# Opening order, load grouping, VectorE splits and half-width stack reads in a two-attention decoder layer with experts

## The diff under test

ScalarE's queue issues the first x before anything else; SyncE's queue issues the query weight, all biases in one transfer, and the other weights, each with a semaphore of its own, and TensorE waits for a weight where it first uses it. The six layer norm rows, two output biases and the router bias arrive in one broadcast of 1 MB; the rows of ones of the cross stack are memset in a smaller VectorE tile and spread by a DMA. For the first sequence's four self splits VectorE makes the parts and SyncE issues the stores. Every restack is two transfers of four heads each, with a semaphore each, and a unit waits for its half. The second constants and the residual's bias move behind the first unit; the first sequence's first layer norm is scaled on VectorE. The planner's start times and costs change with this, so the order of work changes too.

```diff
+def on_vector_split(b, s):
+
+    return b == 0 and s < 4
+
+
+def on_vector(b, kind):
+
+    return (b, kind) in ((0, 0), (B - 1, 1))
...
     def begin(self):
-        for ev in (("load_x", 0), ("load_ctx", 0), ("load_res", 0), ("constants",), ("more_constants",), ("add_bias", 0)):
+        for ev in (("load_x", 0), ("constants",), ("load_ctx", 0), ("load_res", 0)):
             self.order.append(ev)
-        self.done["load_x", 0], self.done["load_ctx", 0], self.done["load_res", 0] = 12000.0, 16000.0, 18000.0
-        self.free["pe"] = 12000.0
-        self.free["act"] = self.free["dve"] = 13000.0
+        self.done["load_x", 0], self.done["load_ctx", 0], self.done["load_res", 0] = 6000.0, 14000.0, 16000.0
+        self.free["pe"] = self.free["act"] = self.free["dve"] = 6000.0
         self.begun = False
...
             self.a_job(1716, 1400, ready, self.parts_free[i] or 0.0)
-            done = self.use("pool", self.a_slots[-1] + self.HOP, 5100)
+            if on_vector_split(*ev[1:]):
+                done = self.use("dve", self.a_slots[-1] + self.HOP, 1800) + 1200
+            else:
+                done = self.use("pool", self.a_slots[-1] + self.HOP, 5100)
             d["split",] = 0
...
+            if (n, kt) == (0, QT - 1):
+                self.order += [("more_constants",), ("add_bias", 0)]
...
-        ln_gb = sb("ln_gb", [P, 6, D])
+        rows_b = sb("rows_b", [P, 8 * D + E])
+        ln_gb = rows_b[:, 0:6 * D].rearrange("p (i n) -> p i n", i=6)
+        out_b = rows_b[:, 6 * D:8 * D].rearrange("p (i n) -> p i n", i=2)
+        router_b = rows_b[:, 8 * D:8 * D + E]
...
-        first_in = sem("first_in")
-        const_in = sem("const_in")
+        weight_in = {n: sem("in_" + n) for n in ("sa_wq", "sa_wk", "sa_wv", "sa_wo", "ca_wq", "ca_wk", "ca_wv", "ca_wo", "router_w")}
+        biases_in, rows_b_in = sem("biases_in"), sem("rows_b_in")
         const_made = sem("const_made")
         const_cast = sem("const_cast")
+        xt_first, ident_cast, ones_made, ones_in, warmed_up = sem("xt_first"), sem("ident_cast"), sem("ones_made"), sem("ones_in"), sem("warmed_up")
...
+        ONES = 2048
+        ones_wide = probs[1][0:PARTS, :, :].rearrange("p j t -> p (j t)")[:, 0:ONES // 2].bitcast(BF16)
...
-        CASTS = 8
+        CASTS = 4
         PER_STORE = 16 * len(Q_RUNS)
+
+        def stored(no):
+
+            if no < 4:
+                return part_first[no % 2], PER_STORE * (no // 2 + 1)
+            return part_out[no % 2], PER_STORE * (no // 2 - 1)
 
 
         @block.sync
         def _(sp):
-            for n in ("sa_wq", "sa_wk", "sa_wv"):
-                sp.dma_start(w[n][:, :, :], a[n].rearrange("(c p) n -> p c n", p=P)).then_inc(first_in, 16)
-            with nc.allow_non_contiguous_dma(reason="six columns of 256 numbers"):
-                for n, t in bias.items():
-                    sp.dma_start(t[:, :], a[n].rearrange("(c p) -> p c", p=P)).then_inc(first_in, 16)
-            for n in ("ca_wk", "ca_wv", "sa_wo", "ca_wq", "ca_wo"):
-                sp.dma_start(w[n][:, :, :], a[n].rearrange("(c p) n -> p c n", p=P)).then_inc(const_in, 16)
-            sp.dma_start(router_w[:, :, :], a["router_w"].rearrange("(c p) n -> p c n", p=P)).then_inc(const_in, 16)
-            for i, n in enumerate(("sa_bo", "ca_bo")):
-                sp.dma_start(out_b[:, i, :], a[n].rearrange("(o n) -> o n", o=1).to_broadcast([P, D])).then_inc(const_in, 16)
-            for i, n in enumerate(("ln1_g", "ln1_b", "ln2_g", "ln2_b", "ln3_g", "ln3_b")):
-                sp.dma_start(ln_gb[:, i, :], a[n].rearrange("(o n) -> o n", o=1).to_broadcast([P, D])).then_inc(const_in, 16)
-            sp.dma_start(router_b[:, :], a["router_b"].rearrange("(o n) -> o n", o=1).to_broadcast([P, E])).then_inc(const_in, 16)
+            sp.dma_start(w["sa_wq"][:, :, :], a["sa_wq"].rearrange("(c p) n -> p c n", p=P)).then_inc(weight_in["sa_wq"], 16)
+            sp.dma_start(biases[:, :], a["biases"]).then_inc(biases_in, 16)
+            for n in ("sa_wk", "sa_wv", "ca_wk", "ca_wv"):
+                sp.dma_start(w[n][:, :, :], a[n].rearrange("(c p) n -> p c n", p=P)).then_inc(weight_in[n], 16)
+
+            sp.wait_ge(ones_made, 1)
+            sp.dma_start(k_stack[1][KR:KM, :, :].rearrange("p h t -> p (h t)").rearrange("p (c t) -> p c t", t=ONES),
+                         ones_wide[:, :].unsqueeze(1).to_broadcast([PARTS, H * SE // ONES, ONES])).then_inc(ones_in, 16)
+            sp.dma_start(rows_b[:, :], a["rows"].to_broadcast([P, 8 * D + E])).then_inc(rows_b_in, 16)
+            for n in ("sa_wo", "ca_wq", "ca_wo", "router_w"):
+                target = router_w if n == "router_w" else w[n]
+                sp.dma_start(target[:, :, :], a[n].rearrange("(c p) n -> p c n", p=P)).then_inc(weight_in[n], 16)
 
             for ev in ORDER:
                 k = ev[0]
-                if k == "restack":
+                if k == "split" and on_vector_split(*ev[1:]):
+                    b, s = ev[1:]
+                    no = NO.split[ev]
+                    sp.wait_ge(split_done, no + 1)
+                    for g0, groups, j0, step in split_target(s)[3]:
+                        src = parts[no % 2][:, j0:j0 + (groups if step else 1), :]
+                        if not step:
+                            src = src.to_broadcast([P, groups, S])
+                        sp.dma_start(parts_dram[s, g0:g0 + groups].rearrange("g p t -> p g t"), src).then_inc(part_first[no % 2], 16)
+                elif k == "restack":
                     b, s = ev[1:]
                     no = NO.split["split", b, s]
                     stack, h0, t0, runs = split_target(s)
-
-                    if b:
-                        sp.wait_ge(pv_done, NO.last_pv(b - 1, 0 if s < 4 else 1, (h0 + 7) // G) + 1)
-                    sp.wait_ge(part_out[no % 2], PER_STORE * (no // 2 + 1))
-                    sp.dma_start(stack[0:KR, h0:h0 + 8, t0:t0 + S], parts_dram[s].rearrange("g (r h) t -> (g r) h t", h=8)).then_inc(stack_in[s], 16)
...
+                    sp.wait_ge(*stored(no))
+                    for i in range(2):
+                        h = h0 + G * i
+
+                        if b:
+                            sp.wait_ge(pv_done, NO.last_pv(b - 1, 0 if s < 4 else 1, h // G) + 1)
+                        sp.dma_start(stack[0:KR, h:h + G, t0:t0 + S],
+                                     parts_dram[s].rearrange("g (r h) t -> (g r) h t", h=8)[:, G * i:G * (i + 1), :]).then_inc(stack_in[s][i], 16)
...
                 elif k == "more_constants":
-                    pool.wait_ge(const_made, 12)
-                    nc.gpsimd.memset(ones_rows(k_stack[1]), ONE_PAIR).then_inc(const_made, 1)
-                    pool.wait_ge(const_made, 13)
-                    nc.gpsimd.memset(v_ext[1][:, :, :, HD:HD + 1], 1.0).then_inc(const_made, 1)
-                    nc.gpsimd.memset(v_ext[1][:, :, :, HD + 1:], 0.0).then_inc(const_made, 1)
-                    pool.wait_ge(const_in, 16 * N_LOADS)
-                elif k == "split":
+                    pool.wait_ge(rows_b_in, 16)
...
+                    pool.wait_ge(split_done, no)
...
-            pe.wait_ge(first_in, 16 * FIRST_LOADS)
+
+            def x_there(b):
+                if b:
+                    pe.wait_ge(xt_in, 16 * b)
+                else:
+                    pe.wait_ge(xt_first, 16)
...
                     if s < 4:
-                        pe.wait_ge(xt_in, 16 * (b + 1))
+                        x_there(b)
                     elif s < 8:
                         pe.wait_ge(ctx_in, 16 * (b + 1))
-                        if b == 0:
-                            pe.wait_ge(const_in, 16 * N_LOADS)
                     else:
                         pe.wait_ge(a_free, NO.a["norm_turn", b, 0] + DC)
+                    if b == 0:
+                        pe.wait_ge(weight_in[wname], 16)
...
                         for s in stacks_of(kind, u):
-                            pe.wait_ge(stack_in[s], 16 * (b + 1))
+                            pe.wait_ge(stack_in[s][u % 2], 16 * (b + 1))
                         if kind == 0 and n == 0:
                             pe.wait_ge(const_made, 12)
-                            pe.wait_ge(const_cast, 1)
...
+                            pe.wait_ge(ident_cast, 1)
...
-                            pe.wait_ge(const_cast, 4)
+                            pe.wait_ge(ones_made, 6)
                         elif kind and b == 0 and u == 0:
-                            pe.wait_ge(const_made, 15)
...
-                    if b == 0 and kind == 0:
-                        pe.wait_ge(const_in, 16 * N_LOADS)
+                    if b == 0:
+                        pe.wait_ge(weight_in["ca_wo" if kind else "sa_wo"], 16)
...
-            sc.wait_ge(first_in, 16 * FIRST_LOADS)
+            sc.dma_start(xt[:, :, :], xt_d[:, :, 0:S]).then_inc(xt_first, 16)
+            sc.wait_ge(biases_in, 16)
+
+            nc.scalar.activation(warm[:, :], biases[:, 0:1], ACT.Exp).then_inc(warmed_up, 1)
...
```

(117 more changed lines are left out.)

## The program it belongs to

```python
def _attn(q_in, k_in, v_in, wq, bq, wk, bk, wv, bv, wo, bo, causal):
    Q = (q_in @ wq + bq).reshape(Bq, Sq, H, HD)
    Kp = (k_in @ wk + bk).reshape(Bq, Sk, H, HD)
    V = (v_in @ wv + bv).reshape(Bq, Sk, H, HD)
    scores = jnp.einsum('bqhd,bkhd->bhqk', Q, Kp) / jnp.sqrt(jnp.float32(HD))
    if causal:
        scores = jnp.where(mask, scores, -jnp.inf)
    a = jax.nn.softmax(scores, axis=-1)
    o = jnp.einsum('bhqk,bkhd->bqhd', a, V).reshape(Bq, Sq, Dm)
    return o @ wo + bo
...
x = _layernorm(x + _attn(x, x, x, ..., True), ln1_g, ln1_b)
x = _layernorm(x + _attn(x, encoder_output, encoder_output, ..., False), ln2_g, ln2_b)
x = _layernorm(x + _moe(x, router_w, router_b, e_w1, e_b1, e_w2, e_b2), ln3_g, ln3_b)
```

## Baseline

| what | value |
|---|---|
| time, median of 3 runs | 1214.7 us (1212.97 to 1214.93) |
| profiled execution, its own time | 1213.69 us |
| its span in the profile | 1211.9 us |
| PE (TensorE matmul) busy | 1021.5 us, 84% of the span |
| DVE (VectorE) busy | 580.7 us, 48% |
| ACT (ScalarE) busy | 580.7 us, 48% |
| POOL (GpSimd) busy | 393.4 us, 32% |
| mean granted clock of TensorE | 0.929 of full speed |

### Profiler output for the unedited kernel

The page is one execution under the profiler, slowest core; times in us unless marked ns, Lnnn a source line. Parts: engine busy times, 40 slices in busy tenths (PEclk is TensorE's granted clock), DMA queues, the critical chain, the costliest instruction groups (busy, mean ns, idle before and its releaser), DMA issues. The chain is left out here.

```text
span 1211.9 us, 18739 instructions
## 1 busy us (share of the span) xinstructions
PE 1021.5 (84%) x6222; PEld 578.6 (48%) x6223; DVE 580.7 (48%) x927; ACT 580.7 (48%) x1172; POOL 393.4 (32%) x518
## 2 busy tenths in 40 slices
PE   3789879789899899899899999975359999999920
PEld 1444534333334544334433243310249999999920
DVE  2144442677676465676758677830402112121157
ACT  1245445167566456566566656654123334443322
POOL 5877486472000286000273302052111111111123
PEclk8889999899999999899999999987669999999965
DMA  6795444421500621300822302011121323134041
GB/s 174 233 261 168 140 123 145 133 81 44 131 2 20 173 96 54 80 2 1 247 88 53 102 17 63 1 67 40 51 90 43 105 90 109 51 114 149 32 147 69
DMA packets 61147, 114.83 MB, mean 95 GB/s; under 512 B 9120, under 2 KB 44704, under 8 KB 58656
## 3 DMA queue, kind: packets, MB, share of 16 engines
q1 hardware_dynamic: 44352, 64.86, 19.7%
q0 software_dynamic: 15104, 48.80, 11.6%
q10 hardware_dynamic: 1632, 0.39, 0.1%
HBM read 70.08 MB, written 43.56 MB: 94 GB/s over the span
## 5 line engine op out<-in xcount | busy, mean ns | idle before, releaser
L1098 DVE TENSOR_REDUCE max_q<-v_slot 128x1 f32<-128x1024 f32 (+3 forms) x352 | 398.7, 1171 | 157.5 <-PE v_slot L918 80.4
L1047 ACT ACTIVATE probs<-a_bank 128x512 f32<-128x512 f32 (+1 forms) x688 | 362.2, 591 | 216.7 <-PE a_bank L945 137.1
L945 PE MATMUL a_bank<-q_stack_cross,k_stack_cross 99*128 99x512 bf16 x512 | 168.3, 391 | 31.9 <-issue 11.4
L918 PE MATMUL v_slot<-k_stack_cross,q_stack_cross 96*128 96x512 bf16 x512 | 151.9, 384 | 9.8 <-DVE max_q L1098 6.9
L1415 ACT ACTIVATE hidden<-a_bank,b 128x128 f32<-128x128 f32 x216 | 79.4, 368 | 163.6 <-PE a_bank L1379 149.9
L960 PE MATMUL o_bank<-probs,v_cross 128*32 128x512 f32 x1024 | 139.9, 619 | 4.7 <-ACT probs L1047 1.4
L1387 PE MATMUL v_slot<-stack_or_weights,hidden 128*128 128x256 f32 x576 | 130.3, 379 | 0.0
L945 PEld LDWEIGHTS a_bank<-q_stack_cross,k_stack_cross 99*128 99x128 bf16 x512 | 46.7, 98 | 161.2 <-ACT probs L1047 88.0
L810 POOL CAST max_p<-max_q 128x16 bf16<-128x16 f32 x32 | 6.5, 202 | 334.7 <-DVE max_q L1098 334.7
L1344 POOL DMA_INDIRECT token_out<-y_row,to_i x36 | 34.5, 957 | 242.0 <-DVE y_row L1505 242.0
L1387 PEld LDWEIGHTS v_slot<-stack_or_weights,hidden 128*128 128x128 f32 x576 | 106.6, 190 | 13.0
(11 more groups left out here) (205 smaller groups left out, 1183.9 us busy)
## 6 DMA issues: line engine op xcount, KB each, us to landing
stack_or_weights<-in_e_w SPq DMA_DIRECT2D x16, 1024.0 KB, 7.8
parts_scratch<-parts POOLq DMA_DIRECT2D x40, 384.0 KB, 3.1
stack_or_weights<-parts_scratch SPq DMA_DIRECT2D x16, 768.0 KB, 7.3
k_stack_cross<-parts_scratch SPq DMA_DIRECT2D x16, 768.0 KB, 8.0
parts_scratch<-parts POOLq DMA_DIRECT2D x40, 256.0 KB, 3.2
q_stack_cross<-parts_scratch SPq DMA_DIRECT2D x8, 768.0 KB, 11.1
parts_scratch<-parts POOLq DMA_DIRECT2D x40, 128.0 KB, 2.8
x_slots<-slots_in SPq DMA_DIRECT2D x38, 129.0 KB
```

What stands on the lines that cost most here:

```text
L918: last = nc.tensor.matmul(slot[:, half * S:(half + 1) * S], lhs, k_stack[1][0:KR, G * u + j, half * S:(half + 1) * S], start=True, stop=True)
L945: last = nc.tensor.matmul(bank[:, i * cols:(i + 1) * cols], lhs, q_stack[kind][0:KM, G * u + j, q0:S], start=True, stop=bool(kind))
L1047: nc.scalar.activation(probs[tile % 2][:, js[0]:js[-1] + 1, q0:S], a_bank[at % AS][:, 0:len(js) * (S - q0)].rearrange("p (j t) -> p j t", ...
L1098: nc.vector.tensor_reduce(most, rows, X, ALU.max, negate=True).then_inc(v_free, 1)
```

## Timing with the edit

The kernel now needs 0.98% more time.

The changed kernel took 1224.55 us (median of 10 runs, 1218.82 to 1229.09) against 1213.62 us before (10 runs): ratio 1.0098, 95% interval 1.0073 to 1.0123. It is about 11 us slower. The profiled execution took 1225.92 us, its span is 1224.2 us.

A forecast was written before the change was run, and what follows sets the result against it. The prediction took TensorE as busiest overall (84% of the span), the opening as bound by loads and the split, store, restack chain. Savings of 7.2 + 5.2 + 3 = 15.4 us from 1213.62 us gave 1199 us, range 1186 to 1209.

The forecast's parts named there:

- the time saved early should stay saved: After the opening: TensorE's work is unchanged and it is mostly busy, so the 15.4 us saved early should last.
- the sum: In the opening: 7.2 + 5.2 + 3 = 15.4 us saved, with nothing set against it for the doubled restack issues.
- The way to a slower end: In attention: the planner's new order makes TensorE wait more than the opening saves, about 1222 us; slower had chance 0.06.
- through all of attention: How far the planner's new order was said to reach, in the case that ends slower at about 1222 us.
- 7.2 us from the earlier start: At TensorE's first matmul: X should be there at about 7.5 us, so TensorE starts about 7.2 us sooner.
- 5.2 us from the router bias's wait: At the first encoder matmul: the 5.2 us wait goes nearly whole, as an encoder weight no longer waits for fifteen loads.
- 3 us from VectorE's splits and the half restacks: Between 40 and 50 us: about 3 of 4.7 us idle go, with first splits off GpSimd and half restacks releasing units.
- First maxima near 30 us: In the opening: the first row maxima start near 30 us, not earlier, instead of at 48.63 us.
- held by 5 MB of loads: In the opening: about 5 MB at 233 to 236 GB/s takes 21 us, with the first splits' stores queued behind.

## Afterwards

### Why the prediction was wrong

The main cause of the outcome is the order of work. The change gives the planner new start times (x at 6 us, engines free at 6 us) and new costs for four splits and two norms, and the plan that comes out is worse by 26.5 us with the new loads and transfers (1224.6 against 1198.0 us for the same parts in the old order) and by 30.7 us with the old ones (1243.9 against 1213.2 us). The rest of the change is worth 15 us, so the kernel ended 11 us slower.

**"The work that TensorE has to do stays the same, and after the opening it is mostly busy, so the time saved early should stay saved."** This is the step that failed: TensorE was not kept busy, and the sum set nothing against the new order, which cost 26.5 us. At first the lead carried. The self units of two sequences ended 14.4 us earlier, at 193.9 instead of 208.3 us, of which 5 to 6 us are three projections of 1.8 to 2.0 us each that the new plan has behind that point and the old one ahead of it. Then the lead was lost. The old plan sent the first sequence's two cross query projections off from 192.1 us on and had most of the last self unit left for TensorE while they were split, stored and restacked. The new plan put them behind that unit, at 196.0 us, and behind two cross key projections of the second sequence, which ran at 183.2 and 194.3 us where the old plan had them at 115.6 and 138.9 us. TensorE was busy 29.5 of 50 us from 200 to 250 us where it had been busy 40.3. The turn of the first cross unit (the transpose of its result) came at 288.5 us instead of 277.8, so 10.7 us of the loss are there by then.

Holding those two key splits back until the queries are placed took the kernel from 1224.6 to 1214.5 us. That is 10 us of the cost of the order. An 11 us wait for GpSimd's step on the row maxima was still there, with the norm and residual of the second sequence and two splits ahead of it. How the other 16.5 us divide was not taken apart.

**The way to a slower end was named**: the new order makes TensorE wait for stacks or buffers later on by more than the opening saves, for about 1222 us. That is what happened, within 3 us. But it was given a chance of 6%, although the new order can be worked out from the planner's code before anything runs. It also does not reach "through all of attention": TensorE's two lists are the same from the 330th of 1389 pieces of work on, which the kernel before reaches at about 285 us, and by the turn of the first cross unit at 288.5 us the order had cost 18.4 of its 26.5 us.

**The sum: 7.2 us from the earlier start, 5.2 us from the router bias's wait, 3 us from VectorE's splits and the half restacks.** Its 15.4 us are close to what the new parts gave in the old order (15.1 us), but by luck, as other terms made it up. With whole restacks those parts gave nothing that can be measured (1212.9 us, ratio 0.9991 with an interval of 0.9969 to 1.0014). TensorE did start 8.7 us sooner, and the 5.2 us wait went, but a wait of 6.7 us for the encoder came, whose transfer took 16.0 instead of 9.8 us, and one of 9.0 us for the first stack. The half restacks, of which a part of 3 us was expected, are worth 14.9 us beside the other new parts. A unit of four heads starts when its own half has landed, and a half is overwritten when its own unit's weighted values are done, in every sequence and not only in the first.

Why the encoder takes longer was argued and not tried alone. It fits the broadcast rows: before, this megabyte went out in nine transfers from 14.5 us on; now it goes out as one at 4.9 us, beside the encoder. The Trainium skill, DMA: Bandwidth & Descriptors, under "Issuing engines are not separate DMA queues", says that transfers from ScalarE, SyncE and GpSimd run on the same DMA engines and interleave; the trace agrees in so far as the encoder, issued by GpSimd, landed late while SyncE's loads were in flight beside it, at a DMA share of 1.04 and 316 GB/s between 10 and 20 us.

**First maxima near 30 us, held by 5 MB of loads.** They came at 41.8 us. From 25 to 30 us it was not bandwidth that held them: the DMA engines moved 0.02 MB, and SyncE, which had the stores of the third split ahead of the first restack in its program, waited for that split. The loads had a part in it by way of TensorE's list, in which the third split's projection stands behind the encoder values that waited until 19.1 us. With the first two restacks ahead of the third split's stores the maxima came at 32.6 us and the kernel took 1212.1 us, 12.5 us less, still in the new order. This is no part of the order's 26.5 us: in the old order too SyncE has these stores ahead of the first restack, which started at 34.05 us there, and TensorE waits 8.2 us ahead of the first maxima. With the key splits held back and the restacks moved, both at once, the new order took 1206.2 us. The old order, which at 1198.0 us has neither edit, was not run with the restacks moved.

The Trainium skill, DMA: Bandwidth & Descriptors, under "Anatomy of one DMA — SWDGE (gpsimd) path", says that DMA engines do not wait on semaphores and any wait happens on the issuing sequencer; the trace agrees, with idle DMA engines behind a waiting SyncE for 5 us.

### What to carry to other kernels

Where a program's order comes out of a cost model, a new number in the model can change the order far behind the place that it describes: print both orders and compare them before you trust a local sum, and try the parts in the old order and the old parts in the new one, which here split +11 us into +26.5 and -15. An engine that both stores and fetches by a fixed program should fetch what a waiting engine needs before it waits for the next thing to store. And let a consumer wait for the part of a transfer that it reads: two halves with a semaphore each were worth 14.9 us beside the other new parts, which without them gave nothing that can be measured.

### What the runs showed of the hardware

Halving each restack, 768 KB into twice 384 KB, did not halve its way to landing. The pages of the two kernels in the old order, whole restacks first and halves second, give these medians (count, KB each, us to landing):

```profile
stack_or_weights<-parts_scratch SPq DMA_DIRECT2D x16, 768.0 KB, 8.4
k_stack_cross<-parts_scratch SPq DMA_DIRECT2D x16, 768.0 KB, 6.3
q_stack_cross<-parts_scratch SPq DMA_DIRECT2D x8, 768.0 KB, 10.9
```

```profile
stack_or_weights<-parts_scratch SPq DMA_DIRECT2D x32, 384.0 KB, 6.9
k_stack_cross<-parts_scratch SPq DMA_DIRECT2D x32, 384.0 KB, 4.8
q_stack_cross<-parts_scratch SPq DMA_DIRECT2D x16, 384.0 KB, 7.9
```

A half takes 72 to 82% of the time of a whole, 1.5 to 3.0 us less. How the gain of 14.9 us divides between the shorter way and the refilling of four heads at a time was not tried. The split of one 128x512 tile into parts took 0.69 + 0.43 + 0.69 us on VectorE and 1.15 + 0.61 + 1.16 us on GpSimd, and yet the version that has the four VectorE splits, the new loads and whole restacks stood at 0.9991 of the kernel before. TensorE's granted clock was 0.80 over the first 50 us after and 0.93 before. In the kernel after it started earlier and then stood idle twice (6.7 and 9.0 us), and it sat at the lower of its levels, 1.2 GHz, in more of that stretch, so part of the 2.9 us more that it was busy there is slower work and not more of it: eight products of the encoder values took 3.78 us at 19.1 us and 1.89 us at 30.8 us.
